# Two recurrent layers on one core: the last layer-1 matmuls placed behind the input projections, and three small tiles exchanged between SBUF and PSUM

## The chip, the cores and the metric

The kernel runs on one NeuronCore of a Trainium2 chip. The metric is the device time of one launch in microseconds (us), as the median of several runs; lower is better. A profile of one execution shows each engine: TensorE (PE, with its weight loads as PEld), VectorE (DVE), ScalarE (ACT), GpSimd (POOL) and the DMA queue of SyncE (SP). L12 means line 12 of the kernel before. In the changed kernel lines 96 to 346 are one lower in number (L283 is L282 there); from L367 on, the lines of ScalarE and VectorE have the same numbers.

## The reference

An LSTM runs over 128 time steps for 32 sequences of width 128; its output is added to the input. A second recurrence (UGRNN) runs over that sum, and is added as well. The steps of each depend on the step before.

```python
def step(carry, xw_t):                      # layer 0
    prev_h, prev_c = carry
    a = xw_t + prev_h @ Wh                  # xw = x @ Wx + b, for all steps
    i = sigmoid(a[:, :H]); f = sigmoid(a[:, H:2*H])
    o = sigmoid(a[:, 2*H:3*H]); g = tanh(a[:, 3*H:])
    next_c = f * prev_c + i * g
    next_h = o * tanh(next_c)
    return (next_h, next_c), next_h

x = x + layer0(x, cond)

def step(h, xt):                            # layer 1
    m = concatenate([xt, h]) @ weight + bias
    c = tanh(m[:, U:]); g = sigmoid(m[:, :U] + 1.0)
    h_new = g * h + (1.0 - g) * c
    return h_new, h_new

x = x + layer1(x, cond)
```

## The kernel before

Everything lies transposed: the width on the 128 partitions, the 32 sequences along the free dimension, so one step of one gate is a 128x32 tile. The two layers run together, layer 1 one step behind layer 0. Each float32 product of a state with a weight matrix is split into several 16-bit matmuls of 32 columns: the weights into up to three bf16 parts, the state into a high and a low part (layer 0: `h_high`, `h_low`) or into three (layer 1: the upper half of `u`, of `u_rest`, and `u_low`).

The input does not depend on the state, so its part is projected ahead, eight steps at a time (a group, `GS` = 8), into the other of two PSUM banks. There are 16 groups. The work of projecting the next group is spread over the eight steps of the current one, k = 0 to 7: one fp32 matmul of 256 columns each at k = 0 to 5 (`project0` four times, `project1` twice; the profile shows each as two passes), one bias matmul of 512 columns at k = 6, and two at k = 7. The last group has nothing to project.

Every engine has its own instruction queue, worked off strictly in the order of the code, and semaphores between them. TensorE, in the body for step s (L310 to L366): the matmuls of `h_high` for all four gates, those of `h_low` for F, I and G, layer 1's input part for step s-1, `layer1_high`, the `h_low` part of gate O, `layer1_rest`, `layer1_low`, and then the projection. `layer1_low` is two matmuls (L283, from `u_low`), waits for `u_low_ready` (L296), and raises `a1_summed` (L297), for which ScalarE waits.

ScalarE, per step: `forget` (L400), the sigmoid of I and the tanh of G (L403, L404), `out_gate` (L406), `tanh_c` (L410), and behind it layer 1's two tanhs (L415, L416), which wait for `a1_summed`. VectorE, per step: `hidden` (L499, L501, L504), `layer1` of the step before last (L511, L515 and L519, which make `u` and `u_rest`), `keep` (L486, `forget` times `cell`), `layer1_low` (L524, makes `u_low`), `cell_state` (L492, a scan over 64 elements that forms the new cell), and now and then one of two additions of 128 columns (L531, L539). L511 waits for `acts1_ready`, raised by L416..

`cell` and `tanh_c` lie in PSUM, in a bank each (`cell_bank`, `tanh_bank`); `forget` and `out_gate` lie in SBUF. The tile named `a` in the trace is layer 1's PSUM bank, `fo` and `ig` are layer 0's.

Of the kernel before, what the change touches and what calls it, by code (L numbers as in the profile page):

```python
# [10 lines left out]
P = 128  # L11
N = 32  # L12
# [21 lines left out]
def two_layer_recurrence(nc, xt, h_first, wx, wh, b, w1, out_t):  # L34
# [5 lines left out]
    with ctx:  # L40
        def sb(name, shape, dt=F32):
            return ctx.enter_context(nc.sbuf_tensor(name, shape, dt))

        def bank(name):
            return ctx.enter_context(nc.psum_tensor(name, [P, 512], F32))
# [28 lines left out]
        h_low = sb("h_low", [P, PARTS, N], F16)  # L74
        scan_mul = sb("scan_mul", [P, N, 2])
        scan_add = sb("scan_add", [P, N, 2])
        forget = sb("forget", [P, N])
        out_gate = sb("out_gate", [P, N])


# [9 lines left out]

        fo = [bank(f"fo_{i}") for i in range(2)]
        ig = [bank(f"ig_{i}") for i in range(2)]
        cell_bank, tanh_bank = bank("cell_bank"), bank("tanh_bank")
        cell = cell_bank[:, 0:2 * N].rearrange("p (n two) -> p n two", two=2)
        tanh_c = tanh_bank[:, 0:N]
        a1 = [bank(f"a1_{i}") for i in range(2)]

        x_in = [sem(f"x_in{i}") for i in range(2)]
# [128 lines left out]
        def _(pe):  # L227
            def project0(q, c, start):
                nc.tensor.matmul(gate_bank(q, c), wx_s[:, q * P:(q + 1) * P], xT[:, c, :],  # L229
                                 start=start, stop=False, skip_group_check=True)  # L230

            def project1(q, c):
                weights = w1x_gate[:, :] if q == 0 else w1_raw[:, 0, P:2 * P]
                return nc.tensor.matmul(a1[c][:, :].rearrange("p (t g n) -> p t g n", t=GS, g=2)[:, :, q, :],  # L234
                                        weights, xT[:, c, :].rearrange("p (t n) -> p t n", t=GS),
                                        start=q == 0, stop=False, skip_group_check=True)

            def bias0(qs, c):
                both, step = (fo, GATE_O - GATE_F) if qs == (GATE_F, GATE_O) else (ig, GATE_G - GATE_I)
                to = both[c][:, :].rearrange("p (q n) -> p q n", q=2)  # L240
                row = pick[:, qs[0]:qs[1] + 1:step].unsqueeze(2).to_broadcast([P, 2, GS * N])
                nc.tensor.matmul(to, bias_lhs[:, :], row, start=False, stop=False, skip_group_check=True)

            def bias1(c):
                nc.tensor.matmul(a1[c][:, :].rearrange("p (t g n) -> p t g n", t=GS, g=2), bias_lhs[:, :],
                                 pick[:, NG:NG + 2].unsqueeze(1).unsqueeze(3).to_broadcast([P, GS, 2, N]),
                                 start=False, stop=False, skip_group_check=True)

            def first_state(q, done=None):

                mm = nc.tensor.matmul(gate_step(q, 0), wh_raw[:, q * P:(q + 1) * P], condT[:, :],
                                      start=False, stop=True, skip_group_check=True)
                if done is not None:
                    mm.then_inc(done, 1)

            def high(q, j):
                for w in range(3):
                    nc.tensor.matmul(gate_step(q, j), wh_part[:, w, q * P:(q + 1) * P], h_high[:, (j - 1) % PARTS, :],  # L258
                                     start=False, stop=False, skip_group_check=True)

            def low(q, j, done=None):
                for w in range(2):
                    mm = nc.tensor.matmul(gate_step(q, j), wh_part[:, w, q * P:(q + 1) * P],  # L263
                                          h_low[:, (j - 1) % PARTS, :], start=False, stop=w == 1,
                                          skip_group_check=True)
                if done is not None:
                    mm.then_inc(done, 1)

            def layer1_input(j):

                for q in range(2):
                    to = a1_step(j)[:, q * N:(q + 1) * N]
                    for w in range(3):
                        nc.tensor.matmul(to, w1x_part[:, w, q * P:(q + 1) * P], h_high[:, j % PARTS, :],  # L274
                                         start=False, stop=False, skip_group_check=True)
                    for w in range(2):
                        nc.tensor.matmul(to, w1x_part[:, w, q * P:(q + 1) * P], h_low[:, j % PARTS, :],  # L277
                                         start=False, stop=False, skip_group_check=True)

            def layer1_state(j, parts, moving):  # L280
                for q in range(2):
                    for w in range(parts):  # L282
                        mm = nc.tensor.matmul(a1_step(j)[:, q * N:(q + 1) * N], w1h_part[:, w, q * P:(q + 1) * P],  # L283
                                              moving, start=False, stop=parts == 1, skip_group_check=True)
                return mm

            def layer1_high(r, j):
                pe.wait_ge(u_ready, r + 1)
                layer1_state(j, 3, upper(u_of(j - 1)))

            def layer1_rest(r, j):
                pe.wait_ge(u_rest_ready, r + 1)
                layer1_state(j, 2, upper(u_rest[:, (j - 1) % 2, :]))

            def layer1_low(r, j):
                pe.wait_ge(u_low_ready, r + 1)  # L296
                layer1_state(j, 1, u_low[:, (j - 1) % 2, :]).then_inc(a1_summed, 1)  # L297
# [12 lines left out]
            def body(s0, first, last):  # L310
                for j in range(BODY):
                    s, m, k = s0 + j, j // GS, j % GS
                    other = (m + 1) % 2
                    more = not (last and m == 1)
                    r, l = s - 1, (j - 1) % BODY
                    if first and j == 0:
                        first_state(GATE_F, f_summed)
                        first_state(GATE_I)
                        first_state(GATE_G, g_summed)
                        pe.wait_ge(f_ready, 1)  # L320
                        first_state(GATE_O, o_summed)
                        pe.wait_ge(w1_high, 1)
                        project1(0, 0)
                        project1(1, 0).then_inc(x_projected, 1)
                        bias1(0)
                    else:
                        if first and j == 1:
                            pe.wait_ge(wh_split, 4)
                        pe.wait_ge(high_ready, s)
                        for q in (GATE_F, GATE_I, GATE_G, GATE_O):  # L330
                            high(q, j)
                        pe.wait_ge(low_ready, s)
                        low(GATE_F, j, f_summed)
                        low(GATE_I, j)
                        low(GATE_G, j, g_summed)
                        if first and j == 1:
                            pe.wait_ge(w1_split, 6)
                        else:

                            pe.wait_ge(acts1_ready, s - 1)  # L340
                        layer1_input(l)
                        layer1_high(r, l)

                        pe.wait_ge(f_ready, s + 1)
                        low(GATE_O, j, o_summed)
                        layer1_rest(r, l)
                        layer1_low(r, l)
                    if more:
                        if k == 0:
                            pe.wait_ge(x_in[other], s0 + 16 * m + 16)  # L350
                            project0(GATE_F, other, True)
                        if k == 1:
                            project0(GATE_O, other, False)
                        if k == 2:
                            project0(GATE_I, other, True)
                        if k == 3:
                            project0(GATE_G, other, False)
                        if k == 4:
                            project1(0, other)
                        if k == 5:  # L360
                            project1(1, other).then_inc(x_projected, 1)
                        if k == 6:
                            bias0((GATE_F, GATE_O), other)
                        if k == 7:
                            bias0((GATE_I, GATE_G), other)
                            bias1(other)  # L366

            schedule(pe, body)
            pe.wait_ge(acts1_ready, T - 1)
# [238 lines left out]
```

## Time and profile before

| | |
|---|---|
| median of 3 runs | 249.94 us (249.53 to 250.37) |
| the profiled execution | 250.37 us |
| its span in the profile | 248.6 us |
| PE busy | 232.5 us, 94% of the span |
| PEld busy | 181.5 us, 73% |
| DVE busy | 205.2 us, 83% |
| ACT busy | 130.2 us, 52% |
| chain that ended last | PE 69%, DVE 20%, ACT 5%, issue 3% |

A matmul of 32 columns is recorded with about 0.18 us though the next one starts 0.03 us later, so the busy time of PE does not say that PE is at its peak. What one engine waits for is read from the waits and from the order of time. Instructions of ACT and DVE overlap in the same way: one that depends on nothing starts about 0.10 us after the one before it.

### The profile page before, as it was taken

Reading aid. Unit: us, or ns where it says so; the run is one execution under the profiler, and the core shown is the slowest. Engines: PE = TensorE matmul, PEld = TensorE weight load, DVE = VectorE, ACT = ScalarE, POOL = GpSimd, SP = SyncE. Lnnn points to the kernel's source line nnn. Section 1 sums busy time; section 2 is a strip of 40 time slices with the busy share of each in tenths; the row PEclk is TensorE's granted clock in tenths of the full one; section 3 lists DMA queues with packets and bytes.
Section 4 is the critical chain, followed back from the end, with each engine's and each line's share of the span. In section 5 each row is a group of like instructions: output and inputs, shape, how many; then the busy total and the mean of one; then the engine's idle time right before and its main releaser. Section 6 shows DMA issues by size and latency. Waiting matters only on the chain.

```text
span 248.6 us, 14083 instructions
## 1 busy us (share of the span) xinstructions
PE 232.5 (94%) x5604; PEld 181.5 (73%) x5604; DVE 205.2 (83%) x1239; ACT 130.2 (52%) x907; POOL 5.5 (2%) x15
## 2 busy tenths in 40 slices
PE   2999999999999999999999999999999999999772
PEld 2777877778677787877868777787777777777672
DVE  6388888888888888888888888888888888888884
ACT  3354555555545555455555555555555554555541
POOL 1700000000000000000000000000000000000000
PEclk9999999999999999999999999999999999999855
DMA  6001011010100101010010101001010100000000
GB/s 214 8 17 46 26 33 26 24 36 24 49 11 24 40 13 39 21 42 11 21 42 11 42 21 42 11 21 42 11 42 21 42 11 21 21 13 18 13 7 17
DMA packets 12259, 7.42 MB, mean 30 GB/s; under 512 B 1478, under 2 KB 11980, under 8 KB 12236
## 3 DMA queue, kind: packets, MB, share of 16 engines
q1 hardware_dynamic: 11936, 6.82, 9.5%
q8 instruction: 16, 0.26, 0.4%
q10 hardware_dynamic: 300, 0.28, 0.3%
q14 instruction: 7, 0.06, 0.1%
HBM read 5.00 MB, written 2.10 MB: 29 GB/s over the span
## 4 chain that ended last, share of the span: by engine, by line
PE 69%; DVE 20%; ACT 5%; issue 3%; DMA 1%; SPq 0%; DVEq 0%; ACTq 0%
PE a L283 15%; PE fo L258 11%; PE ig L258 6%; PE fo L229 6%; PE ig L229 6%; PE a L274 5%; PE a L234 5%; PE fo L263 5%; DVE cell_bank L492 4%; PE a L277 4%; PE ig L263 4%; DVE h_high L499 3%; ACT tanh_bank L410 3%; DVE scan_add L486 2%; DVE acts L515 2%
## 5 line engine op out<-in xcount | busy, mean ns | idle before, releaser
L258 PEld LDWEIGHTS fo<-h_high,wh_part 128*128 128x128 bf16 x762 | 36.5, 96 | 48.9 <-DVE h_high L499 48.8
L400 ACT ACTIVATE forget<-fo 128x32 f32<-128x32 f32 x128 | 25.3, 198 | 82.7 <-PE fo L263 80.9
L258 PE MATMUL fo<-h_high,wh_part 128*128 128x32 f16 x762 | 59.2, 179 | 7.1 <-DVE h_high L499 6.9
L263 PE MATMUL fo<-h_low,wh_part 128*128 128x32 f16 x508 | 52.9, 180 | 0.0
L274 PE MATMUL a<-h_high,w1x_part 128*128 128x32 f16 x768 | 45.1, 177 | 0.8 <-DVE h_low L504 0.8
L277 PE MATMUL a<-h_low,w1x_part 128*128 128x32 f16 x512 | 41.9, 177 | 0.0
L499 DVE SCALAR_TENSOR_TENSOR h_high<-out_gate,tanh_bank 128x32 f16<-128x32 f32 x128 | 23.9, 187 | 20.5 <-ACT tanh_bank L410 16.4
L492 DVE TENSOR_TENSOR_SCAN cell_bank<-scan_mul,scan_add 128x64 f32<-128x64 f32 x128 | 38.3, 299 | 1.0 <-ACT scan_add L404 0.5
L283 PE MATMUL a<-acts,w1h_part 128*128 128x32 bf16 x768 | 38.7, 177 | 0.0
L258 PE MATMUL ig<-h_high,wh_part 128*128 128x32 f16 x762 | 38.4, 177 | 0.0
L406 ACT ACTIVATE out_gate<-fo 128x32 f32<-128x32 f32 x128 | 25.3, 198 | 20.5 <-PE fo L263 20.5
L274 PEld LDWEIGHTS a<-h_high,w1x_part 128*128 128x128 bf16 x768 | 34.8, 96 | 0.9 <-ACT acts L416 0.9
L283 PE MATMUL a<-u_rest,w1h_part 128*128 128x32 bf16 x512 | 32.3, 177 | 0.0
L263 PE MATMUL ig<-h_low,wh_part 128*128 128x32 f16 x508 | 32.0, 177 | 0.0
L277 PEld LDWEIGHTS a<-h_low,w1x_part 128*128 128x128 bf16 x512 | 31.0, 96 | 0.0
L263 PEld LDWEIGHTS fo<-h_low,wh_part 128*128 128x128 bf16 x508 | 29.8, 96 | 0.0
L415 ACT ACTIVATE acts<-a 128x64 f32<-128x64 f32 x128 | 28.0, 219 | 1.5 <-PE a L283 1.5
L283 PEld LDWEIGHTS a<-acts,w1h_part 128*128 128x128 bf16 x768 | 28.3, 96 | 0.0
L519 DVE TENSOR_TENSOR u_rest<-acts 128x32 f32<-128x32 f32 x128 | 24.6, 192 | 4.4
L515 DVE SCALAR_TENSOR_TENSOR acts<-pair 128x32 f32<-128x32 f32 x128 | 24.6, 192 | 4.4
L511 DVE SCALAR_TENSOR_TENSOR pair<-acts 128x64 f32<-128x64 f32 x128 | 27.8, 217 | 0.5 <-ACT acts L416 0.5
L504 DVE SCALAR_TENSOR_TENSOR h_low<-hT,h_high 128x32 f16<-128x32 f32 x128 | 24.5, 191 | 4.4
(79 smaller groups left out, 440.8 us busy)
## 6 DMA issues: line engine op xcount, KB each, us to landing
xT<-in_x_dram SPq DMA_DIRECT2D x16, 128.0 KB, 2.1
x_add<-in_x_dram SPq DMA_DIRECT2D x32, 64.0 KB, 1.9
out_dram<-outT SPq DMA_DIRECT2D x32, 64.0 KB, 1.6
wx_s<-in_L_cond_Wx_dram SPq DMA_DIRECT2D x1, 256.0 KB, 3.1
wh_raw<-in_L_cond_Wh_dram ACTq DMA_DIRECT2D x1, 256.0 KB, 3.4
w_raw<-in_L_cond_weight_dram SPq DMA_DIRECT2D x1, 256.0 KB, 3.9
bias_rows<-in_biases_dram ACTq DMA_DIRECT2D x1, 3.0 KB
condT<-in_cond_dram ACTq DMA_DIRECT2D x1, 16.0 KB, 4.1
```

The lines of the kernel that those rows point to most:

```text
L229: nc.tensor.matmul(gate_bank(q, c), wx_s[:, q * P:(q + 1) * P], xT[:, c, :], start=start, stop=False, skip_group_check=True)
L258: nc.tensor.matmul(gate_step(q, j), wh_part[:, w, q * P:(q + 1) * P], h_high[:, (j - 1) % PARTS, :], start=False, stop=False, skip_group_c ...
L263: mm = nc.tensor.matmul(gate_step(q, j), wh_part[:, w, q * P:(q + 1) * P], h_low[:, (j - 1) % PARTS, :], start=False, stop=w == 1, skip_gr ...
L274: nc.tensor.matmul(to, w1x_part[:, w, q * P:(q + 1) * P], h_high[:, j % PARTS, :], start=False, stop=False, skip_group_check=True)
L277: nc.tensor.matmul(to, w1x_part[:, w, q * P:(q + 1) * P], h_low[:, j % PARTS, :], start=False, stop=False, skip_group_check=True)
L283: mm = nc.tensor.matmul(a1_step(j)[:, q * N:(q + 1) * N], w1h_part[:, w, q * P:(q + 1) * P], moving, start=False, stop=parts == 1, skip_gr ...
L400: nc.scalar.activation(forget[:, :], gate_step(GATE_F, j), ACT.Sigmoid).then_inc(f_ready, 1)
L415: nc.scalar.activation(acts1[:, 0:4:3, i, :], a1_step(j).rearrange("p (g n) -> p g n", g=2), ACT.Tanh)
L492: nc.vector.tensor_tensor_scan(cell[:, :, :].rearrange("p n two -> p (n two)"), scan_mul[:, :, :].rearrange("p n two -> p (n two)"), scan_ ...
L499: nc.vector.scalar_tensor_tensor(out=h_high[:, j % PARTS, :], in0=out_gate[:, :], scalar=LIFT, in1=tanh_c[:, :], op0=ALU.mult, op1=ALU.mul ...
L511: nc.vector.scalar_tensor_tensor(out=pair1[:, :, :], in0=acts1[:, 0:2, i, :], scalar=1.0, in1=acts1[:, 2:4, i, :], op0=ALU.add, op1=ALU.mu ...
L515: nc.vector.scalar_tensor_tensor(out=u_of(j), in0=pair1[:, 0, :], scalar=0.5, in1=pair1[:, 1, :], op0=ALU.mult, op1=ALU.add).then_inc(u_re ...
```

## The change

Two things. On TensorE, `layer1_low` (the two `u_low` matmuls and the raise of `a1_summed`) moves from ahead of the step's projection to behind it. And three tiles change places: `cell` moves from PSUM to SBUF, `forget` from SBUF to PSUM, and `tanh_c` shares a bank with `forget`. In the trace of the changed kernel `forget` and `tanh_c` both bear the name of their bank, `late_bank`.

```diff
-        forget = sb("forget", [P, N])
+        cell = sb("cell", [P, N, 2])
...
-        cell_bank, tanh_bank = bank("cell_bank"), bank("tanh_bank")
-        cell = cell_bank[:, 0:2 * N].rearrange("p (n two) -> p n two", two=2)
-        tanh_c = tanh_bank[:, 0:N]
+        late_bank = bank("late_bank")
+        forget, tanh_c = late_bank[:, 0:N], late_bank[:, N:2 * N]
...
                         low(GATE_O, j, o_summed)
                         layer1_rest(r, l)
-                        layer1_low(r, l)
                     if more:
...
                         if k == 7:
                             bias0((GATE_I, GATE_G), other)
                             bias1(other)
+                    if not (first and j == 0):
+                        layer1_low(r, l)
```

TensorE, a step with an fp32 projection (k = 2), before:

```order
L283 MATMUL a_1<-u_rest,w1h_part 128x32 [waits u_rest_ready]
L283 MATMUL a_1<-u_rest,w1h_part 128x32 x3
L283 MATMUL a_1<-u_low,w1h_part 128x32 [waits u_low_ready]
L283 MATMUL a_1<-u_low,w1h_part 128x32
L229 MATMUL ig<-xT,wx_s 128x256
L258 MATMUL fo<-h_high,wh_part 128x32 [waits high_ready]
```

The same place in the changed kernel:

```order
L282 MATMUL a_1<-u_rest,w1h_part 128x32 [waits u_rest_ready]
L282 MATMUL a_1<-u_rest,w1h_part 128x32 x3
L228 MATMUL ig<-xT,wx_s 128x256
L282 MATMUL a_1<-u_low,w1h_part 128x32 [waits u_low_ready]
L282 MATMUL a_1<-u_low,w1h_part 128x32
L257 MATMUL fo<-h_high,wh_part 128x32 [waits high_ready]
```

The projection now stands between `u_rest` and `u_low`, and `u_low` is the last thing ahead of the next step.

TensorE, the last step of a group (k = 7), with its two bias matmuls, before:

```order
L263 MATMUL fo<-h_low,wh_part 128x32 x2
L283 MATMUL a_1<-u_rest,w1h_part 128x32 x4
L283 MATMUL a_1<-u_low,w1h_part 128x32 x2
L242 MATMUL ig<-pick,bias_lhs 128x512
L245 MATMUL a_0<-pick,bias_lhs 128x512
```

And in the changed kernel:

```order
L262 MATMUL fo<-h_low,wh_part 128x32 x2
L282 MATMUL a_1<-u_rest,w1h_part 128x32 x4
L241 MATMUL ig<-pick,bias_lhs 128x512
L244 MATMUL a_0<-pick,bias_lhs 128x512
L282 MATMUL a_1<-u_low,w1h_part 128x32 x2
```

Both bias matmuls now come first. The order on the other engines is as before. On VectorE, the engine at the end of layer 1's chain, a step of the changed kernel reads:

```order
L511 SCALAR_TENSOR_TENSOR pair<-acts 128x64 [waits acts1_ready]
L515 SCALAR_TENSOR_TENSOR acts<-pair 128x32 [waits pair1_ready]
L519 TENSOR_TENSOR u_rest<-acts 128x32 [waits u_ready]
L486 TENSOR_TENSOR scan_add<-late_bank,cell 128x32 [waits f_ready]
L524 TENSOR_TENSOR u_low<-u_rest 128x32 [waits u_rest_ready]
L492 SCALAR_TENSOR_TENSOR cell<-scan_mul,scan_add 128x64 [waits scan_in_ready]
```

Only the names of L486's and L492's tiles differ from the kernel before, where they read `forget` and `cell_bank`.

## Rows read from the trace of the kernel before

**Rows 1.** Windows, first to last `h_high`: us, busy (count) per engine, granted clock, DMA.
```profile
10.84:243.29 232.45, 225.13 (x5562) 175.50 (x5559) 197.78 (x1201) 125.53 (x889) 0.35 (x1) 0.98 0.09 26
```

**Rows 2.** Waits: engine, tile, line <- releaser: us in total, times, longest us.
```profile
PEld fo L258 <- DVE h_high L499: 48.8, 126, 0.6
...
ACT acts L415 <- PE a L283: 1.5, 1, 1.5
```

**Rows 3.** Timeline, DVE, one step: start us, us, engine, line, operation, tiles, count.
```profile
132.08 0.19 DVE L499 SCALAR_TENSOR_TENSOR h_high<-out_gate,tanh_bank 128x32 f16<-128x32 f32 x1
...
132.50 0.22 DVE L511 SCALAR_TENSOR_TENSOR pair<-acts 128x64 f32<-128x64 f32 x1
132.75 0.19 DVE L515 SCALAR_TENSOR_TENSOR acts<-pair 128x32 f32<-128x32 f32 x1
132.98 0.19 DVE L519 TENSOR_TENSOR u_rest<-acts 128x32 f32<-128x32 f32 x1
133.13 0.19 DVE L486 TENSOR_TENSOR scan_add<-forget,cell_bank 128x32 f32<-128x32 f32 x1
133.23 0.18 DVE L524 TENSOR_TENSOR u_low<-u_rest 128x32 bf16<-128x32 f32 x1
133.35 0.30 DVE L492 TENSOR_TENSOR_SCAN cell_bank<-scan_mul,scan_add 128x64 f32<-128x64 f32 x1
133.90 0.19 DVE L499 SCALAR_TENSOR_TENSOR h_high<-out_gate,tanh_bank 128x32 f16<-128x32 f32 x1 [0.25 <-ACT tanh_bank L410]
```

**Rows 4.** Timeline, ACT, the same step.
```profile
132.90 0.20 ACT L400 ACTIVATE forget<-fo 128x32 f32<-128x32 f32 x1 [0.63 <-PE fo L263]
...
133.68 0.18 ACT L410 ACTIVATE tanh_bank<-cell_bank 128x32 f32<-128x32 f32 x1
133.78 0.22 ACT L415 ACTIVATE acts<-a 128x64 f32<-128x64 f32 x1
133.88 0.20 ACT L416 ACTIVATE acts<-a 128x32 f32<-128x32 f32 x1
```

**Rows 5.** Timeline, PE, the same step and the first matmul of the next.
```profile
133.26 0.25 PE L283 MATMUL a<-u_rest,w1h_part 128*128 128x32 bf16 x4
133.47 0.21 PE L283 MATMUL a<-u_low,w1h_part 128*128 128x32 bf16 x2
133.54 0.68 PE L229 MATMUL ig<-xT,wx_s 128*128 128x256 f32 x2
134.14 0.24 PE L258 MATMUL fo<-h_high,wh_part 128*128 128x32 f16 x3
```

**Rows 6.** Timeline, PE, prologue and first steps.
```profile
9.99 0.68 PE L234 MATMUL a<-xT,w1x_gate 128*128 128x256 f32 x2
10.50 0.59 PE L234 MATMUL a<-xT,w_raw 128*128 128x256 f32 x2
10.93 0.38 PE L245 MATMUL a<-pick,bias_lhs 128*128 128x512 bf16 x1
...
12.48 0.25 PE L283 MATMUL a<-u_rest,w1h_part 128*128 128x32 bf16 x4
12.59 0.20 PE L283 MATMUL a<-u_low,w1h_part 128*128 128x32 bf16 x2
```

**Rows 7.** Groups by line and shape: line, engine, tiles, count, busy us, mean ns, idle.
```profile
L387 ACT ACTIVATE w1x_rest<-w_raw 128x128 f32<-128x128 f32 x1 | 0.3, 293 | 0.0
...
L382 ACT ACTIVATE blank<-blank 128x1 f32<-128x1 f32 x1 | 0.2, 203 | 0.0
...
L441 DVE MEMSET scan_mul<- 128x64 f32 x1 | 0.1, 112 | 0.0
...
L443 DVE MEMSET cell_bank<- 128x64 f32 x1 | 0.1, 112 | 0.0
```

**Rows 8.** Windows before and in the last steps, columns as in rows 1.
```profile
226.00:230.00 4.00, 3.76 (x106) 2.84 (x102) 3.48 (x23) 2.22 (x17) 0.00 (x0) 1.00 0.09 25
...
234.00:238.00 4.00, 2.79 (x84) 2.54 (x84) 3.41 (x22) 2.29 (x17) 0.00 (x0) 0.61 0.08 20
```

## The prediction, made before the change was run

> **What bounds the kernel now.** I read the busy time over the loop first, then the waits, then one step of the recurrence engine by engine in the timeline. TensorE is marked busy for 225.1 of the 232.45 us between the first and the last `h_high` [rows 1], which tempts one to call it the bound. The waits say otherwise: in 126 of the 127 steps its weight loads stop for `h_high`, 48.8 us in all [rows 2]. So TensorE has some free time at the end of each step, and what it does there costs nothing as long as nobody else waits for it.
>
> One step, from one `h_high` (L499) to the next, is 132.08 to 133.90, 1.82 us [rows 3]. All offsets below count from 132.08. The layer-0 chain through it is: the gate matmuls, `forget` at 0.82 for 0.20 [rows 4], the product L486 at 1.05 (1.02 plus 0.03 of signalling), the scan L492 at 1.27 for 0.30, tanh L410 at 1.60 for 0.18 [rows 4], and `h_high` at 1.82 [rows 3]. Every one starts about 0.03 after the one before has ended, so this chain is the bound. Layer 1 runs beside it, one step behind. Its tanhs L415 and L416 start at 1.70 and 1.80, right behind tanh L410 on ScalarE, and they waited for matmuls of layer 1 only once in the whole run, at the very end [rows 2]. L416 takes 0.20, so with 0.03 of signalling L511 could start at 2.03, which is 0.21 into the next step; it starts at 0.42, when VectorE's own order lets it [rows 3, 4]. **Layer 1 therefore has 0.21 us of slack before L511**, and a further 0.03 to 0.04 behind it, because L486 waits for `forget`: L519 starts at 0.90 and an instruction that waits for nothing follows 0.11 later (L486 to L524 is 0.10), at 1.01, not 1.05. About 0.25 us altogether.
>
> **The move of `layer1_low`.** Now the four `u_rest` matmuls start at 1.18, `u_low` at 1.39 and the projection at 1.46 [rows 5]. `u_low` waits for L524 (1.15 + 0.18 + 0.06 = 1.39); without that wait it would stand 0.11 behind `u_rest`, as in the first steps, 12.48 to 12.59 [rows 6]. The change gives the gap of 0.10 to the projection. That by itself is worth nothing: TensorE waits for `h_high` afterwards, so finishing 0.10 sooner ends in a longer wait.
>
> What it costs is the place of `u_low`, now behind the projection, which starts 0.11 after `u_rest`. How long a projection (two fp32 passes of 256 columns) holds TensorE is the **term the sum hangs on**. In the steps nothing waits closely behind it. In the prologue one does: 9.99 to 10.50, 0.51, and the next 10.50 to 10.93, 0.43 [rows 6]. The first has the same recorded length as the loop's (0.68 against 0.59 for the second) [rows 5, 6], so I take 0.51; 0.43 is the lower bound. The upper bound is 0.60, from the projection's start to the next step's first matmul, 133.54 to 134.14 [rows 5].
>
> So `u_low` moves to 1.18 + 0.11 + 0.51 = 1.80. Its two matmuls last 0.21 [rows 5] and 0.04 goes by before ScalarE starts: L415 at 2.05 instead of 1.70. L416 0.10 later, 0.20 + 0.03 more, and L511 can start at 2.38, which is 0.56 into the next step and not 0.42. That is 0.35 later than 0.21, more than the slack of 0.25.
>
> Behind L511 the VectorE queue is in order: L515, L519, then L486, L524 and the scan of layer 0. So a late layer 1 delays layer 0's cell directly. And it feeds itself: a later L519 delays `u_rest` on TensorE, the projection, `u_low`, the tanhs, and the next L511. The new bound is this loop, summed from rows: L511 to L515 0.25, to L519 0.23, to the `u_rest` matmuls 0.25 (0.19 + 0.06) [rows 3], to the projection 0.11, to `u_low` 0.51, to L415 0.25, to L416 0.10, to L511 0.23. Total 1.93; the rounding of eight rows leaves 1.93 to 1.94. `u_of` reaches TensorE at L515 + 0.25, then six matmuls and two of O take 0.20 more, so that branch comes 0.03 before the one through L519 and adds nothing. Against 1.82 the loop costs 0.115 a step.
>
> How many steps: 15 of the 16 groups of eight have projections. Steps k = 0 to 5 hold an fp32 one: 90, less step 0, which has no layer 1: 89. 89 x 0.115 = +10.2 us. At k = 6 there is one bias matmul of 512 columns. Its occupancy is 0.38 recorded less 0.17 (0.68 recorded against 0.51 held, above), 0.21; the loop is 1.63 and hides. At k = 7 there are two, 0.42: the loop is 1.84 to 1.85, 15 x 0.03 = +0.5 us. The last eight steps have none and stay as they are.
>
> One credit: 232.45 us for 127 steps [rows 1] is 1.83 a step and not 1.82, about 1.3 us in all; in a few steps the scan starts later than in the one shown. Where layer 1 is the loop, layer 0's chain has about 0.15 of slack in a step and swallows part of this. I take -0.6.
>
> **The move of `cell`, `forget` and `tanh_c`.** Three instructions on the chain change memories.
> `forget` is now written to PSUM. The nearest pair is L400, PSUM to SBUF, 0.20, against L410, PSUM to PSUM, 0.18 [rows 4]: -0.02.
> L410 now reads SBUF. ScalarE from SBUF took 203 ns for one element (L382) and 293 ns for 128 (L387) [rows 7], so about 225 for 32, less 0.02 for a PSUM target: 0.21, against 0.18, +0.03.
> The scan writes SBUF. A memset of 64 floats took 112 ns into `cell_bank` and 112 into `scan_mul` [rows 7], which says 0. The most it could save is the distance to another 64-element instruction that touches no PSUM, L511: 0.30 against 0.22 [rows 3], -0.08. I take 0, because the memset pair differs in the target only and L511 also in its arithmetic. L486 has one PSUM operand before and after, 0.
> The sum is +0.01 on layer 0's chain, between -0.07 and +0.01. It counts only where that chain is the bound, in some 23 steps (15 at k = 6 and the last 8): +0.2 us, or at best -1.6. In the other steps layer 1's loop contains none of the three, and the edit is worth nothing. PSUM sharing costs nothing: `tanh_c` is read at 0 to 0.3 and written at 1.60, `forget` written at 0.82 and read at 1.05.
> The memset pair says that a VectorE write to PSUM costs no more than one to SBUF. The Trainium skill (Perfetto Trace Analysis, section Optimizing Scalar/DVE Operations) puts VectorE's data access at about 60 ns in SBUF and 125 in PSUM. By that rule the scan would be an estimated 0.065 shorter, the free steps would gain 1.3 us in place of losing 0.2, and the sum would be 258.8; in layer 1's loop it would change nothing.
>
> **Sum.** 10.2 + 0.5 - 0.6 + 0.2 = +10.3 us. The profiled execution took 250.37 us (span 248.6 and 1.8 around it), 0.43 over the median of 249.94. So 260.7 for such an execution, and **260.3 us** for a median.
>
> **Rivals.**
> A. The projection holds TensorE only 0.43, as the second one of the prologue did, because its weights are loaded ahead. Loop 1.85: (89 + 15) x 0.03 = +3.1, 253 us. For it: `u_rest`'s short matmuls might let the fp32 weights load early. Against: in the loop the recorded length is 0.68, not 0.59. With 0.60 held instead, 89 x 0.20 = +18, 268 us.
> B. The other side, faster. `u_low` behind the projection delays nobody and the scan's SBUF write saves its 0.08. It decides at a hold of 0.40: below that, L511 stays inside the slack of 0.25. Price: 127 x -0.07 = -9, 241 us. No row has a projection under 0.43, and two things must hold at once.
> C. The edit does nothing: hold at or below 0.40 and the memories cancel, 250 to 251.5 us.
> D. TensorE's clock. Its grant averages 0.98 over the loop [rows 1]. It is 1.00 (2.4 GHz) at 226 to 230 us, where TensorE was busy 3.76 of 4.00, and 0.61, on its way to 1.2 GHz, at 234 to 238, with 2.79 busy [rows 8]: it falls in the last steps, which have no projection. The change spreads the same matmuls over 6% more time. If the clock fell in the loop, a projection would hold twice its time, at least 2 x 0.43 = 0.86, and the loop would be 2.28: 89 x 0.46 = +41, 291 us. The projections stay where they are, so I doubt it.
>
> **How the numbers follow.** Forecast (hold 0.47 to 0.55, 256 to 265 us) 0.79; A low 0.08, A high 0.05; B 0.03; C 0.03; D 0.02. The range of 8 in 10 is 255.5 to 265.5. Faster by over 0.3% (what a measurement of this kernel can tell from no change) 0.03, same 0.03, slower 0.94.
>
> **What would show it.** The after profile should have: `u_low` matmuls 0.5 us behind the projection's start; L415 waiting for them in about 104 steps (it waited once); L511 waiting for L416 likewise; ScalarE's wait for `f_summed` and TensorE's for `h_high` still there, since neither is the bound; steps of 1.93 at k = 0 to 5 and about 1.82 at k = 6 and in the last eight; L410 near 0.21, L400 near 0.18, the scan at 0.30. Wrong would be: L415 still following L410 by 0.10 (B or C), a granted clock under 1.00 in the loop (D), or steps of 1.85 (A).

## The result, and the profile after

The changed kernel took **261.15 us** (median of 4 runs, 260.88 to 261.54) against 249.76 for the kernel before beside it: a ratio of 1.0454, 95% interval 1.0428 to 1.0479. It is slower by 11.4 us, and the prediction was 260.3.

| | before | after |
|---|---|---|
| median | 249.76 us | 261.15 us |
| span of the profiled execution | 248.6 us | 259.4 us |
| first to last `h_high` (127 steps) | 232.45 us [rows 1] | 244.43 us |
| DVE busy | 205.2 us, 83% | 209.6 us, 81% |
| ACT busy | 130.2 us, 52% | 142.6 us, 55% |
| chain that ended last | PE 69%, DVE 20%, ACT 5% | PE 43%, DVE 30%, ACT 13% |

The chain that ended last now runs through VectorE and ScalarE far more, where it went through TensorE's queue. Its costliest lines mix both layers (L282 9%, L410 7%, L492 6%, L511 and L515 5% each), so by itself it does not say which loop sets the pace; the waits and the order of time do. The waits of the changed kernel, columns as in [rows 2]:

```profile
ACT late_bank L400 <- PE fo L262: 46.1, 127, 1.3
ACT out_gate L406 <- PE fo L262: 30.7, 127, 0.4
PEld fo L257 <- DVE h_high L499: 27.6, 114, 0.6
ACT acts L415 <- PE a L282: 26.1, 103, 1.5
...
DVE pair L511 <- ACT acts L416: 0.7, 2, 0.5
```

L415 waited for layer 1's matmuls once before [rows 2]; now it does in 103 steps, 26.1 us. TensorE still waits for `h_high` in 114 steps, which suggests that it has not become the bound; experiment 7 tests that. (Such a count holds only waits that stand open: experiment 1 lists 52 with the same 0.24 us from `h_high` to its first matmul.)

One step of the changed kernel on VectorE (timeline), with the `h_high` that ends it and the next L511, to be laid beside [rows 3]:

```profile
137.57 0.19 DVE L499 SCALAR_TENSOR_TENSOR h_high<-out_gate,late_bank 128x32 f16<-128x32 f32 x1
...
137.89 0.19 DVE L504 SCALAR_TENSOR_TENSOR h_low<-hT,h_high 128x32 f16<-128x32 f32 x1
138.14 0.23 DVE L511 SCALAR_TENSOR_TENSOR pair<-acts 128x64 f32<-128x64 f32 x1
138.40 0.19 DVE L515 SCALAR_TENSOR_TENSOR acts<-pair 128x32 f32<-128x32 f32 x1
138.63 0.19 DVE L519 TENSOR_TENSOR u_rest<-acts 128x32 f32<-128x32 f32 x1
138.74 0.18 DVE L486 TENSOR_TENSOR scan_add<-late_bank,cell 128x32 f32<-128x32 f32 x1
...
138.97 0.28 DVE L492 TENSOR_TENSOR_SCAN cell<-scan_mul,scan_add 128x64 f32<-128x64 f32 x1
139.52 0.19 DVE L499 SCALAR_TENSOR_TENSOR h_high<-out_gate,late_bank 128x32 f16<-128x32 f32 x1 [0.27 <-ACT late_bank L410]
...
140.09 0.23 DVE L511 SCALAR_TENSOR_TENSOR pair<-acts 128x64 f32<-128x64 f32 x1
```

The same step on TensorE, beside [rows 5]:

```profile
138.88 0.26 PE L282 MATMUL a<-u_rest,w1h_part 128*128 128x32 bf16 x4
138.99 0.68 PE L228 MATMUL ig<-xT,wx_s 128*128 128x256 f32 x2
139.50 0.20 PE L282 MATMUL a<-u_low,w1h_part 128*128 128x32 bf16 x2
139.76 0.24 PE L257 MATMUL fo<-h_high,wh_part 128*128 128x32 f16 x3
```

And on ScalarE, beside [rows 4]:

```profile
138.39 0.18 ACT L400 ACTIVATE late_bank<-fo 128x32 f32<-128x32 f32 x1 [0.28 <-PE fo L262]
...
139.28 0.20 ACT L410 ACTIVATE late_bank<-cell 128x32 f32<-128x32 f32 x1
139.75 0.22 ACT L415 ACTIVATE acts<-a 128x64 f32<-128x64 f32 x1 [0.26 <-PE a L282]
139.87 0.19 ACT L416 ACTIVATE acts<-a 128x32 f32<-128x32 f32 x1
```

The step takes 1.95 us and no longer 1.82. Layer 1's loop can be read off in these rows: L511 138.14, L515 138.40 (0.26), L519 138.63 (0.23), the `u_rest` matmuls 138.88 (0.25), projection 138.99 (0.11), `u_low` 139.50 (0.51), L415 139.75 (0.25), L416 139.87 (0.12), L511 140.09 (0.22). The sum is 1.95, exactly the step. Layer 0's side has air in it: `forget` ends at 138.57 and L486, which needs it, starts only at 138.74, 0.11 behind L519 as the queue orders it. Before, the two stood 0.03 apart, with the product waiting for `forget`.

Groups by line and shape (mean ns after the busy time), for the four instructions whose memories changed, in the kernel before:

```profile
L492 DVE TENSOR_TENSOR_SCAN cell_bank<-scan_mul,scan_add 128x64 f32<-128x64 f32 x128 | 38.3, 299 | 1.0 <-ACT scan_add L404 0.5 <-issue 0.4
L400 ACT ACTIVATE forget<-fo 128x32 f32<-128x32 f32 x128 | 25.3, 198 | 82.7 <-PE fo L263 80.9 <-PE fo L251 1.8
L486 DVE TENSOR_TENSOR scan_add<-forget,cell_bank 128x32 f32<-128x32 f32 x128 | 24.2, 189 | 3.5 <-ACT forget L400 3.5
L410 ACT ACTIVATE tanh_bank<-cell_bank 128x32 f32<-128x32 f32 x128 | 23.3, 182 | 5.8 <-DVE cell_bank L492 0.9
```

And three of them in the changed kernel:

```profile
L492 DVE TENSOR_TENSOR_SCAN cell<-scan_mul,scan_add 128x64 f32<-128x64 f32 x128 | 36.7, 287 | 0.9 <-issue 0.5 <-ACT scan_add L404 0.3
...
L410 ACT ACTIVATE late_bank<-cell 128x32 f32<-128x32 f32 x128 | 25.9, 202 | 5.3 <-DVE cell L492 0.9
...
L400 ACT ACTIVATE late_bank<-fo 128x32 f32<-128x32 f32 x128 | 23.3, 182 | 46.8 <-PE fo L262 46.1 <-PE fo L250 0.7
```

Windows of the changed kernel, columns as in [rows 1], for the clock [rows 8]:

```profile
226.00:230.00 4.00, 3.90 (x91) 3.22 (x89) 3.31 (x21) 2.20 (x14) 0.00 (x0) 1.00 0.08 20
...
238.00:242.00 4.00, 3.41 (x104) 2.91 (x102) 3.41 (x22) 2.11 (x14) 0.00 (x0) 1.00 0.08 25
242.00:246.00 4.00, 3.08 (x102) 2.82 (x100) 3.41 (x22) 2.24 (x17) 0.00 (x0) 0.60 0.05 16
```

TensorE kept its full clock (1.00 is 2.4 GHz, over the whole stretch from 12 to 242 us) while there were projections and lost it, as before, in the last eight steps.

### The profile page after: what moved, and what is told of

The parts are those of the page before. It is cut to its first block, busy times and chain, and to the rows that moved or that the text cites. A ratio compares the mean times of both kernels' runs of the same rounds, so it can differ in the third digit from the quotient of the medians.

```text
span 259.4 us, 14083 instructions
## 1 busy us (share of the span) xinstructions
PE 233.6 (90%) x5604; PEld 198.4 (76%) x5604; DVE 209.6 (81%) x1239; ACT 142.6 (55%) x907; POOL 5.3 (2%) x15
## 4 chain that ended last, share of the span: by engine, by line
PE 43%; DVE 30%; ACT 13%; issue 8%; DMA 2%; POOL 2%; ACTq 0%; POOLq 0%; DVEq 0%
PE a L282 9%; PE fo L257 8%; ACT late_bank L410 7%; DVE cell L492 6%; DVE h_high L499 6%; DVE pair L511 5%; DVE acts L515 5%; PE a L273 4%; PE ig L257 4%; DVE scan_add L486 4%; PE fo L262 3%; PE ig L228 3%; ACT acts L416 3%; PE fo L228 3%; PE a L233 3%
## 5 line engine op out<-in xcount | busy, mean ns | idle before, releaser
L400 ACT ACTIVATE late_bank<-fo 128x32 f32<-128x32 f32 x128 | 23.3, 182 | 46.8 <-PE fo L262 46.1
L415 ACT ACTIVATE acts<-a 128x64 f32<-128x64 f32 x128 | 28.4, 222 | 26.1 <-PE a L282 26.1
L499 DVE SCALAR_TENSOR_TENSOR h_high<-out_gate,late_bank 128x32 f16<-128x32 f32 x128 | 24.0, 187 | 23.1 <-ACT late_bank L410 17.8
L282 PE MATMUL a<-acts,w1h_part 128*128 128x32 bf16 x768 | 40.3, 179 | 0.1
L282 PEld LDWEIGHTS a<-u_low,w1h_part 128*128 128x128 bf16 x256 | 24.3, 98 | 17.3
L492 DVE TENSOR_TENSOR_SCAN cell<-scan_mul,scan_add 128x64 f32<-128x64 f32 x128 | 36.7, 287 | 0.9 <-issue 0.5
L282 PE MATMUL a<-u_rest,w1h_part 128*128 128x32 bf16 x512 | 33.7, 180 | 0.0
L511 DVE SCALAR_TENSOR_TENSOR pair<-acts 128x64 f32<-128x64 f32 x128 | 28.7, 224 | 5.5 <-ACT acts L416 0.7
L282 PEld LDWEIGHTS a<-acts,w1h_part 128*128 128x128 bf16 x768 | 27.9, 96 | 3.9 <-DVE acts L515 0.2
L410 ACT ACTIVATE late_bank<-cell 128x32 f32<-128x32 f32 x128 | 25.9, 202 | 5.3 <-DVE cell L492 0.9
L504 DVE SCALAR_TENSOR_TENSOR h_low<-hT,h_high 128x32 f16<-128x32 f32 x128 | 24.7, 193 | 4.4
```

What stands on the lines that cost most here:

```text
L410: nc.scalar.activation(tanh_c[:, :], cell[:, :, 1], ACT.Tanh).then_inc(tanh_c_ready, 1)
L415: nc.scalar.activation(acts1[:, 0:4:3, i, :], a1_step(j).rearrange("p (g n) -> p g n", g=2), ACT.Tanh)
L492: nc.vector.tensor_tensor_scan(cell[:, :, :].rearrange("p n two -> p (n two)"), scan_mul[:, :, :].rearrange("p n two -> p (n two)"), scan_ ...
L499: nc.vector.scalar_tensor_tensor(out=h_high[:, j % PARTS, :], in0=out_gate[:, :], scalar=LIFT, in1=tanh_c[:, :], op0=ALU.mult, op1=ALU.mul ...
L504: nc.vector.scalar_tensor_tensor(out=h_low[:, j % PARTS, :], in0=hT[:, j % RING, :], scalar=LIFT, in1=h_high[:, j % PARTS, :], op0=ALU.mul ...
L511: nc.vector.scalar_tensor_tensor(out=pair1[:, :, :], in0=acts1[:, 0:2, i, :], scalar=1.0, in1=acts1[:, 2:4, i, :], op0=ALU.add, op1=ALU.mu ...
```

## The experiments

The theory: the move closes a loop of layer 1 through the projection, and that loop (1.95 us) exceeds layer 0's chain (1.82). Rivals: the exchange of the three tiles costs part of it; any lateness of layer 1 costs, with no threshold; TensorE itself is the bound.

**1. The move alone.** The kernel before with only this edit:

```diff
                         layer1_rest(r, l)
-                        layer1_low(r, l)
...
+                    if not (first and j == 0):
+                        layer1_low(r, l)
```

> Only layer1_low moves behind the projection; cell, forget and tanh_c stay where they were. Loop theory (layer 1's own loop through the projection sets the pace): steps of 1.95 us at k = 0 to 5, L415 waiting for the u_low matmuls about 103 times, 261 to 262 us, no different from the changed kernel beyond 0.5 us, since none of the three tiles is in that loop. Rival (the exchange of tiles, with forget and tanh_c in one bank, costs part of the 11 us): 250 to 257 us.

Measured: 262.42 us, ratio 1.0472 (1.0443 to 1.0502), which overlaps the changed kernel's interval. The median is 0.4 over the range expected. In the two traces the steps behind the first differ by 0.3: they sum to 241.7 us here, to 242.0 in the changed kernel and to 230.2 in the kernel before. The first step took 4.06 us here and 2.45 there; it differs from one execution to the next. The waits with the move alone:

```profile
ACT acts L416 <- PE a L283: 26.9, 103, 1.5
```

(L416 is L415 of the others.) The same 103 waits, with nearly the same total (26.1 in the changed kernel). The move alone makes the loss.

**2. The tiles alone.** The changed kernel with `layer1_low` back ahead of the projection:

```diff
                         layer1_rest(r, l)
+                        layer1_low(r, l)
...
-                    if not (first and j == 0):
-                        layer1_low(r, l)
```

> Only the tiles change places; layer1_low stays ahead of the projection. From the changed kernel's rows the chain of layer 0 gains 16 ns on L400 and 12 on the scan and loses 20 on L410: -8 ns a step, -1.0 us, 248.7 us. My prediction had +0.01 us a step: 251.2. Rival (the exchange costs part of the 11 us): 253 or more.

Measured: 250.41 us against 250.44 for the kernel before beside it, ratio 1.0017 (0.9991 to 1.0044): no change that can be told. The gain of 1.0 that this expectation named did not come. Where layer 0's chain is the bound, the groups read:

```profile
L491 DVE TENSOR_TENSOR_SCAN cell<-scan_mul,scan_add 128x64 f32<-128x64 f32 x128 | 37.3, 291 | 0.9 <-issue 0.5 <-ACT scan_add L403 0.3
L409 ACT ACTIVATE late_bank<-cell 128x32 f32<-128x32 f32 x128 | 25.9, 203 | 3.6 <-DVE cell L491 0.9
L485 DVE TENSOR_TENSOR scan_add<-late_bank,cell 128x32 f32<-128x32 f32 x128 | 24.7, 193 | 3.2 <-ACT late_bank L399 3.2
...
L399 ACT ACTIVATE late_bank<-fo 128x32 f32<-128x32 f32 x128 | 23.3, 182 | 81.5 <-PE fo L262 79.9 <-PE fo L250 1.6
```

Against the kernel before (299, 182, 189 and 198 ns for the same four): the scan -8, tanh +21, the product +4, `forget` -16, together +1 ns a step, 0.1 us. In the traces the steps behind the first sum to 0.4 us more than in the kernel before (230.53 against 230.17). The exchange is worth nothing that the times can show, and the 11 us do not come from it.

**3. Behind the bias matmuls only.**

```diff
                         layer1_rest(r, l)
+                        if k < 6:
+                            layer1_low(r, l)
...
-                    if not (first and j == 0):
+                    if k >= 6:
                         layer1_low(r, l)
```

> The changed kernel, but layer1_low stands behind the projection only at k = 6 and 7 (one and two bias matmuls) and ahead of it at k = 0 to 5. Loop theory: a loop of 1.65 at k = 6 hides, one of 1.86 at k = 7 costs 0.03 in 15 steps: 0.5 us over the tiles alone, 249 to 251 us. Rival (being late by any amount costs, since VectorE's queue is in order): 0.2 and 0.4 us in 15 steps each, +9 us, 258.

Measured: 250.98 us, ratio 1.0040 (1.0014 to 1.0065), 0.57 over the tiles alone. The two intervals overlap, but the traces place the difference: the steps after two bias matmuls took 0.48 us more in sum than with the tiles alone (25.97 against 25.49, 14 steps), those after one 0.03. L415 (L417 here) waited 16 times: in the 15 steps behind two bias matmuls and at the end, and never behind one.

```profile
ACT acts L417 <- PE a L282: 3.9, 16, 1.5
```

`u_low` is late by 0.1 us in each k = 6 step too (1.50 behind `h_high` and not 1.38), and that costs nothing.

**4 and 5. Part of the projection ahead.** Each fp32 projection is issued in two parts, 128 columns ahead of `u_low` and 128 behind; and in another kernel 192 and 64.

```diff
-                            project0(GATE_F, other, True)
...
+                        project_half(k, other, 0)
...
                     if not (first and j == 0):
                         layer1_low(r, l)
+                    if more:
+                        project_half(k, other, 1)
```

`project_half(k, other, 0)` issues the first columns of the projection of step k, `project_half(k, other, 1)` the rest.

> The changed kernel with each fp32 projection cut in two halves of 128 columns, one ahead of u_low and one behind. Loop theory: a half holds TensorE for about 0.30 us, an estimate between half of 0.51 and the whole; loop 1.95 - 0.51 + 0.30 = 1.74, under the 1.82 of layer 0, so 249 to 251 us. If a half holds as long as a whole because of its weight loads: 261. If the cost were in proportion to the columns ahead of u_low: +5 us, 255.

> As the kernel with each fp32 projection in two parts, but 192 columns ahead of u_low and 64 behind. The trace of the halves shows 0.30 us held by 128 columns and the changed kernel 0.51 by 256, so 192 hold about 0.40: layer 1's loop 1.95 - 0.51 + 0.40 = 1.84, 0.02 to 0.03 over layer 0's 1.82 in 89 steps, +2 us over the halves, about 253 us. If there were no threshold and the cost ran straight from the halves (251.2) to the whole (261.2), it would be 256.

Measured: 251.24 us for the halves, 0.24 over the range expected, ratio 1.0046 (1.0029 to 1.0063), and 253.42 for three quarters, 1.0120 (1.0063 to 1.0177). TensorE in the two, timeline, 128 columns first:

```profile
133.54 0.47 PE L229 MATMUL ig<-xT,wx_s 128*128 128x128 f32 x2
133.84 0.20 PE L300 MATMUL a<-u_low,w1h_part 128*128 128x32 bf16 x2
133.90 0.47 PE L229 MATMUL ig<-xT,wx_s 128*128 128x128 f32 x2
```

```profile
133.78 0.57 PE L229 MATMUL ig<-xT,wx_s 128*128 128x192 f32 x2
134.19 0.20 PE L300 MATMUL a<-u_low,w1h_part 128*128 128x32 bf16 x2
134.24 0.41 PE L229 MATMUL ig<-xT,wx_s 128*128 128x64 f32 x2
```

128 columns hold TensorE 0.30 us, 192 hold 0.41, 256 hold 0.51. The loops are 1.74, 1.85 and 1.95, and only those over 1.82 cost. The traces say it without the scatter of the start: the 89 steps that follow an fp32 projection sum to 163.1 us with the tiles alone, 163.1 with the halves, 165.1 with three quarters and 174.0 in the changed kernel. So the halves cost nothing in these steps (what they have over the tiles alone lies in the steps after two bias matmuls), three quarters cost 2.0 us, and the last quarter another 9. A cost in proportion from the halves on would have put three quarters at 256; there is a threshold, by this working at a hold of about 0.38 (1.95 - 0.51 + 0.38 = 1.82).

**6 and 7. A spare matmul ahead of `u_low`, or behind it.** Both are the changed kernel with a bf16 matmul of 512 columns added at k = 0 to 5, writing a bank that nobody reads; nothing else is changed.

```diff
+        spare_bank = bank("spare_bank")
...
+                    if more and k < 6 and not (first and j == 0):
+                        spare()
                     if not (first and j == 0):
                         layer1_low(r, l)
```

In the other kernel the two added lines stand behind `layer1_low`.

> The changed kernel plus one bias-sized matmul of 512 columns per step at k = 0 to 5, into a bank that nobody reads, between the projection and u_low. Loop theory: it holds TensorE 0.21 us inside layer 1's loop, so steps of 2.16 us and +0.21 x 89 = +18.7 us, about 280 us. Rival (a one-way delay that later steps absorb): less than half of that, under 270.

> The same spare matmul, but behind u_low, the last thing of the step. Loop theory: it ends about 2.08 us into a step, before the next step's first matmul at 2.19, where TensorE waits for h_high: 0 to +1 us, 261 to 262 us. Rival (TensorE is the bound, as its busy share of 90% and more suggests): +19 us, 280, like the one ahead.

Measured: ahead, 280.27 us, ratio 1.1215 (1.1151 to 1.1279); behind, 261.25 us, 1.0446 (1.0387 to 1.0505). Ahead it adds 19.1 us, 0.215 in each of 89 steps, the whole of its time. Behind, the same work adds 0.1 us, inside the noise. TensorE of the latter:

```profile
139.89 0.68 PE L229 MATMUL ig<-xT,wx_s 128*128 128x256 f32 x2
140.41 0.20 PE L288 MATMUL a<-u_low,w1h_part 128*128 128x32 bf16 x2
140.46 0.38 PE L250 MATMUL spare_bank<-pick,bias_lhs 128*128 128x512 bf16 x1
140.68 0.23 PE L263 MATMUL fo<-h_high,wh_part 128*128 128x32 f16 x3
```

The spare matmul takes the 0.2 us (140.46 to 140.68) in which TensorE had waited for `h_high`. So TensorE as such is not the bound; the place of the work in its queue is what counts. And in the kernel with the spare ahead, L511's wait, which the changed kernel hardly shows, stands open:

```profile
DVE pair L519 <- ACT acts L424: 24.0, 88, 0.5
```

(L519 and L424 are L511 and L416 of the others.)

**8. `u_rest` behind the projection too.**

```diff
-                        layer1_rest(r, l)
...
                     if not (first and j == 0):
+                        layer1_rest(r, l)
                         layer1_low(r, l)
```

> The changed kernel with layer1_rest behind the projection as well, just ahead of layer1_low. The loop then no longer passes through L519; it goes L511 to L515 0.26, to the acts matmuls 0.25, those and the two of O 0.22, projection 0.51, u_rest 0.11, then 0.25, 0.12 and 0.22 to L511: 1.94, or 0.01 a step less than now, 260 to 261 us. A cost by the number of matmuls behind the projection (6 in place of 2, 0.10 more a step) would give 270.

Measured: 259.59 us, 0.4 under the range expected, ratio 1.0382 (1.0323 to 1.0440), 1.6 us less than the changed kernel, though six matmuls now stand behind the projection and not two. Its `h_high`s on VectorE:

```profile
137.60 0.19 DVE L499 SCALAR_TENSOR_TENSOR h_high<-out_gate,late_bank 128x32 f16<-128x32 f32 x1 [0.27 <-ACT late_bank L410]
139.47 0.19 DVE L499 SCALAR_TENSOR_TENSOR h_high<-out_gate,late_bank 128x32 f16<-128x32 f32 x1
141.39 0.19 DVE L499 SCALAR_TENSOR_TENSOR h_high<-out_gate,late_bank 128x32 f16<-128x32 f32 x1 [0.27 <-ACT late_bank L410]
```

The full step, 139.47 to 141.39, is 1.92 where 1.94 was expected. With L519 out of the loop, it closes through L515 and the `acts` matmuls, the branch that the prediction had as the shorter by 0.03: L515 at 140.28, the `acts` matmuls 140.53, the projection 140.74, `u_rest` 141.25, `u_low` 141.36, L415 141.59. The intervals of the two ratios overlap, so the size of this gain is only roughly measured by them; in the traces the 89 steps sum to 171.9 us here and to 174.0 in the changed kernel. A cost of 0.10 a step (270) is excluded.

None of these kernels beats the kernel before. The theory says why: the wait for `u_low_ready` that the move fills with work lay in time that TensorE had over. No run changed VectorE's order, so how much of layer 1's lateness would reach layer 0 with L486 ahead of L511 is open.

## Why the prediction was right or wrong

**The bound before: right.** TensorE had time over in each step (experiment 7 put 0.21 us of work into such time at no cost), and the slack of layer 1 was a threshold: a hold of 0.30 hides, 0.41 costs 0.02 a step (2.0 us in 89).

**The hold of a projection: right.** 0.51 was read from the prologue; it is 0.51 in the loop, 138.99 to 139.50. Rival A (0.43) falls with that, and B and C, which needed 0.40 or less, too. D falls with the granted clock of 1.00 from 12 to 242 us.

**The loop: right in kind, its sum 0.01 to 0.02 short.** 1.93 to 1.94 was forecast, 1.95 measured. Two rows are longer when their instruction comes out of a wait: L416 follows L415 by 0.12 where I took 0.10 from a step in which both stood queued, and L515 follows L511 by 0.26, not 0.25; the last row is 0.22 for 0.23. In 89 steps the sum's shortfall of 0.015 is +1.3 us. This is the term that was mis-sized.

**The steps that pay: right.** The 103 waits of L415 are 87 of the 89 steps of the sum, all of its 15, and the one at the end that was there before. In the other two of the 89 a late scan (steps of 2.24 and 2.30 us) had held up L410, and L415 with it. The last eight steps took 14.70 us and 14.63 before. A step behind one bias matmul takes 1.82 (129.99 to 131.81), one behind two takes 1.85 (131.81 to 133.66):

```profile
129.99 0.19 DVE L499 SCALAR_TENSOR_TENSOR h_high<-out_gate,late_bank 128x32 f16<-128x32 f32 x1
...
131.81 0.19 DVE L499 SCALAR_TENSOR_TENSOR h_high<-out_gate,late_bank 128x32 f16<-128x32 f32 x1 [0.27 <-ACT late_bank L410]
...
133.66 0.19 DVE L499 SCALAR_TENSOR_TENSOR h_high<-out_gate,late_bank 128x32 f16<-128x32 f32 x1
135.67 0.19 DVE L499 SCALAR_TENSOR_TENSOR h_high<-out_gate,late_bank 128x32 f16<-128x32 f32 x1 [0.27 <-ACT late_bank L410]
...
137.57 0.19 DVE L499 SCALAR_TENSOR_TENSOR h_high<-out_gate,late_bank 128x32 f16<-128x32 f32 x1
```

**The credit: right in kind, smaller than taken.** The step from 133.66 is 2.01, with a late scan, and the one from 135.67 is 1.90: together 3.91 against 2 x 1.95. A late scan is swallowed by the next step, because the loop that sets the pace does not contain it. By the traces the 89 steps grew by 11.2 us (162.85 to 174.04), where 0.13 each would be 11.6: the credit came to 0.4 us and not 0.6.

**The memories: a small net as forecast, one term wrong.** I took 0 for the scan's write to SBUF; like kernel with like it is 8 ns shorter (299 to 291, experiment 2) or 9 (296 in experiment 1 to 287 in the changed kernel). L400 (-16 ns where -20 was derived) and L410 (+20 or 21 where +30 was) had the right sign and about the size. The Trainium skill's figures (Perfetto Trace Analysis, section Optimizing Scalar/DVE Operations) would have given an estimated -65 ns for the scan; the measured difference decides, and it is much nearer to the equal memsets of [rows 7].

**What the sum left out.** The 127 steps grew by 12.0 us (232.45 to 244.43), 1.7 more than my +10.3: about 1.3 from the loop, 0.2 from the credit and 0.2 from a first step of 2.45 and not 2.28. All that lies outside the steps shrank: the first `h_high` came at 9.71 us and not at 10.84. That start differs from one execution to the next (in the profiles of the experiments it came between 10.2 and 12.0 us, and the first step took 1.9 to 4.1); what moves it was not tried. So the close agreement, 261.15 against 260.3, is in part luck: in the profiled execution a shortfall in the steps and an early start partly cancel.

**A sign that I had named did not show as I put it.** L511 should have appeared as waiting for L416 in some 100 steps. The waits list it twice. Its lateness hides behind L504's 0.19 us, which ends only 0.06 before L511 starts (137.89 + 0.19 to 138.14). The wait is seen in the offset from `h_high`, 0.57 where it was 0.42, and in experiment 6.

## What to carry to other kernels

On an in-order queue, ask of each piece what waits for its end, not only how long it is: moving a result that another engine needs behind work that nobody needs yet costs all of that work's length that exceeds the slack (here 0.13 us a step of a hold of 0.51), even while the queue is idle elsewhere in the step. Where two recurrences share their engines, sum each one's own loop around all engines; the longer one sets the step, and shortening anything that is only in the other buys nothing. Before filling a wait on an engine, see whether that engine's next wait only becomes longer.

## What the runs showed of the hardware

At a granted clock of 1.00, two fp32 passes hold TensorE 0.30 us at 128 columns, 0.41 at 192 and 0.51 at 256 when they follow short matmuls, about 0.10 more for each 64 columns. A scan of 64 elements is recorded 8 to 9 ns shorter into SBUF than into PSUM (299 against 291, 296 against 287). A ScalarE instruction of 32 elements is recorded 20 or 21 ns longer when it reads SBUF than when it reads PSUM (L410, 202 or 203 against 182) and 16 ns shorter when it writes PSUM than when it writes SBUF (L400, 182 against 198). And an instruction that comes out of a wait has its successor 0.01 us later than one that stood queued (L515 behind L511: 0.26 against 0.25; L415 to L416: 0.12 in the 103 steps with a wait, 0.11 on average in the 127 of the kernel before without one); why was not tried.
